# Cross keys and the second cross queries projected for all heads at once and spread within SBUF, first-layer expert weights cut earlier

**Profile.** How to read it: one execution, slowest core, us unless ns; L and a number is a source line. 1 busy time by engine, 2 the same in 40 slices (tenths; PEclk the granted TensorE clock), 3 DMA queues, 4 the chain that set the end, 5 groups by cost and what they waited for, 6 DMA issues and landing times.

```text
span 195.3 us, 3769 instructions
## 1 busy us (share of the span) xinstructions
PE 177.5 (91%) x1282; PEld 128.8 (66%) x1282; DVE 125.0 (64%) x302; ACT 120.8 (62%) x245; POOL 83.4 (43%) x133
## 2 busy tenths in 40 slices
PE   6443899989999988999999999989999999999993
PEld 5333679655584634537455556535999999999993
DVE  2279979985798799999889789334227333221212
ACT  4950357877748762658868688796942896147340
POOL 2067926964697829977968233130001000000000
PEclk9875589999999999999999999999999999999999
DMA  5930018640000001131130000000000000000000
GB/s 106 278 108 0 2 40 262 211 124 27 3 0 0 3 0 40 61 104 55 40 125 28 0 0 3 0 0 3 0 0 5 2 0 3 19 9 3 0 0 27
DMA packets 7506, 8.27 MB, mean 42 GB/s; under 512 B 1208, under 2 KB 4800, under 8 KB 7488
## 3 DMA queue, kind: packets, MB, share of 16 engines
q1 hardware_dynamic: 6784, 7.68, 13.0%
q10 hardware_dynamic: 704, 0.36, 0.9%
HBM read 6.60 MB, written 0.26 MB: 35 GB/s over the span
## 4 chain that ended last, share of the span: by engine, by line
PE 67%; DVE 22%; issue 6%; DMA 1%; ACT 1%; POOL 1%; DVEq 0%; POOLq 0%
PE s L708 38%; PE avp L708 17%; DVE negmax L529 10%; PE misc L708 8%; DVE q_op L578 2%; DMA x_sb<-x_dram 1%; DVE stats L503 1%; PE misc L748 1%; DVE q_rows L551 1%; DVE negmax_parts L538 1%; DVE own_part L561 1%; DVE negmax_parts L537 1%; PE misc L755 1%; PE misc L724 1%; POOL rstd L274 1%
## 5 line engine op out<-in xcount | busy, mean ns | idle before, releaser
L529 DVE TENSOR_REDUCE negmax<-s 128x1 f32<-128x512 f32 (+1 forms) x96 | 60.2, 682 | 6.8 <-PE s L708 6.5
L427 ACT ACTIVATE probs<-s 128x512 f32<-128x512 f32 x96 | 53.6, 594 | 14.6 <-PE s L708 13.7
L312 POOL TENSOR_SCALAR q_op<-negmaxT,col 8x256 fp32r<-8x256 f32 x64 | 31.7, 507 | 17.8 <-ACT negmaxT L415 17.8
L437 ACT ACTIVATE probs<-s,col 128x256 f32<-128x256 f32 x64 | 24.8, 483 | 15.9 <-PE s L708 12.5
L708 PE MATMUL s<-k_cross,q_op 128*128 128x512 f32 x64 | 26.6, 439 | 1.6 <-DVE negmax L529 1.1
L708 PE MATMUL s<-q_op,k_cross 128*128 128x512 f32 x64 | 26.6, 441 | 0.6 <-ACT probs L427 0.5
L367 ACT ACTIVATE flat<-misc,col 128x256 f32<-128x256 f32 (+1 forms) x26 | 13.0, 538 | 15.2 <-PE misc L708 13.7
L274 POOL TENSOR_TENSOR rstd<-veps,mhalf 128x2 f32<-128x2 f32 (+1 forms) x8 | 6.7, 835 | 30.7 <-DVE veps L508 30.6
L708 PE MATMUL s<-k_self,q_op 128*128 128x256 f32 x64 | 14.4, 339 | 5.8 <-DVE k_self L563 5.7
L708 PE MATMUL s<-wT_hi,w_hi 128*128 128x256 f32 x64 | 19.0, 297 | 0.0
L708 PEld LDWEIGHTS s<-k_cross,q_op 128*128 128x128 f32 x64 | 12.0, 188 | 9.7 <-issue 4.1
(11 more groups left out here) (99 smaller groups left out, 291.7 us busy)
## 6 DMA issues: line engine op xcount, KB each, us to landing
w_sb<-w_dram SPq DMA_DIRECT2D x16, 256.0 KB, 3.2
q_op<-q_rows SPq DMA_DIRECT2D x24, 48.0 KB
pw<-proj_dram SPq DMA_DIRECT2D x4, 256.0 KB, 7.4
c_sb<-ctx_in_dram SPq DMA_DIRECT2D x2, 256.0 KB, 8.6
aw<-attn_w_dram SPq DMA_DIRECT2D x1, 256.0 KB, 8.5
out_dram<-x SPq DMA_DIRECT2D x2, 128.0 KB, 1.8
x_sb<-x_dram SPq DMA_DIRECT2D x1, 128.0 KB, 2.8
x_sb<-x_dram ACTq DMA_DIRECT2D x1, 128.0 KB, 7.4
```

The lines of the kernel that those rows point to most:

```text
L312: nc.gpsimd.tensor_scalar(q_op[0:MAX_ROWS, b, groups[gi], j, :], negmaxT[:, u % 2, L * gi:L * (gi + 1)].bitcast(F32), col[0:MAX_ROWS, MAX_ ...
L427: nc.scalar.activation(probs[:, n % NP_TILES, :], s2[:, n % S2_BANKS, :], ACT.Exp, scale=SCALE).then_inc(probs_ready, 1)
L437: last = nc.scalar.activation(probs[:, 2 * (n % 3) + cp, L * q:L * (q + 1)], fc1_ring[f % 4][:, L * q:L * (q + 1)], ACT.Gelu, bias=c(FC1_B ...
L529: nc.vector.tensor_reduce(dst, scores, AXX, ALU.max, negate=True).then_inc(s1_read, 1)
```

**Old kernel.**

| | before |
|---|---|
| time, median of 3 | 197.06 us (196.53 to 198.11) |
| profiled execution, time / span | 197.05 us / 195.3 us |
| TensorE busy (matmuls / weight loads) | 177.5 us / 128.8 us |
| VectorE, ScalarE, GpSimd busy | 125.0, 120.8, 83.4 us |
| mean granted clock of TensorE | 0.965 |
| chain that ended last | PE 67%, DVE 22%, issue 6% |

**Computes.**

```python
q = _ln(latents, sa_ln_g, sa_ln_b)
x = latents + _mha(q, q, sa_in_w, sa_in_b, sa_out_w, sa_out_b)
qc = _ln(x, ca_q_ln_g, ca_q_ln_b)
kv = _ln(tokens, ca_kv_ln_g, ca_kv_ln_b)
x = x + _mha(qc, kv, ca_in_w, ca_in_b, ca_out_w, ca_out_b)
return _fuse_moe(x, moe_ln_g, moe_ln_b, router_w, router_b, e_fc1_w, e_fc1_b, e_fc2_w, e_fc2_b)
```

**Patch.** The four cross-key projections of each batch element (`ck`) become one (`kc`) with weights that are not repeated; the rounded part and the remainder then go to their rows in the strips by SBUF-to-SBUF transfers of 32 partitions each, twelve a projection. The same is done for all cross queries of the second batch element (`cc`); those of the first stay as they were. The edge rows of `k_cross` are filled by two ScalarE instructions (`edges`). The ring `probs` has 11 instead of 12 tiles. Both layers' expert weights load earlier, the first-layer cuts stand earlier in GpSimd's list, and every engine's list of calls is in a new order; the self-attention, the expert layers and all other operations are unchanged.

```diff
-NP_TILES = 12
+NP_TILES = 11
+SPREAD = (("kc", 0), ("kc", 1), ("cc", 1))
+BLOCKS = {"kc": (0, 1, 2), "cc": (0, 2, 1)}
-        pw = sb("pw", [128, 4, G, 128])
+        pw = sb("pw", [128, 3, G, 128])
+        cw = sb("cw", [128, 4, D])
+        low = sb("low", [128, 512], F32R)
...
+            def store(kind, b, k):
+                item, i = (kind, b), BLOCKS[kind][k]
+                n = SPLITS[item]
+                if k == 2:
+                    sp.wait_ge(split_ready, n + 1)
+                else:
+                    sp.wait_ge(part_ready, n + 1)
+                if kind == "kc":
+                    sp.wait_ge(edged[b], 1)
+                else:
+                    sp.wait_ge(s2_full, 16 * (b + 1))
+                for j in range(4):
+                    heads = slice(STRIP * j, STRIP * (j + 1))
+                    to = slice(STRIP * j + MAX_ROWS + DH * i, STRIP * j + MAX_ROWS + DH * (i + 1))
+                    dst = k_cross[to, b] if kind == "kc" else q_op[to, b, :, j, :]
+                    src = (low if k == 2 else part[:, n % STAGES])[heads, 0:width(item)]
+                    sp.dma_start(dst.bitcast(F32), src.bitcast(F32)).then_inc(placed[item][k], 16)
...
-            set_q(0, 0, 1, 0); set_q(0, 0, 1, 1); set_q(0, 0, 1, 2); set_q(0, 0, 1, 3); load_w2(0); load_w2(1); load_w2(2)
+            load_w2(0); load_w2(1); load_w2(2); load_w2(3); load_w2(4); load_w2(5); load_w2(6); load_w2(7); load_w1(0)
+            load_w1(1); set_q(0, 0, 1, 0); set_q(0, 0, 1, 1); set_q(0, 0, 1, 2); set_q(0, 0, 1, 3); load_w1(2)
...
+            add_self_bias(); power("c", 0); norm_context(0, 1); first_parts("sk", 0, 1); power("c", 1); norm_context(1, 1)
+            first_parts("sq", 0, 1); norm_context(1, 0); norm_context(0, 0); first_parts("sq", 1, 0); cut_w1(0)
+            first_parts("sq", 1, 1); first_parts("sk", 1, 0); set_max_rows(0, 0); set_max_rows(0, 1); set_max_rows(0, 2)
+            set_max_rows(0, 3); first_parts("kc", 0); first_parts("sk", 1, 1); first_parts("kc", 1); cut_w1(1)
...
+            def edges(b):
+                act.wait_ge(ld_col, 16)
+                identity(k_cross[:, b].rearrange("p g (a c) -> p (g a) c", c=128), idf[:, :].unsqueeze(1).broadcast_to([128, 16, 128]),
+                         c(EDGE), 0.0).then_inc(edged[b], 1)
...
+                if item in SPREAD:
+                    w = slice(0, width(item))
+                    for n in SPREAD:
+                        if LOWS[n] == LOWS[item] - 1:
+                            dve.wait_ge(placed[n][2], 64)
+                    nc.vector.tensor_tensor(low[:, w], flat[:, j % STAGES, w], part[:, j % STAGES, w].bitcast(F32),
+                                            ALU.subtract).then_inc(split_ready, 1)
+                    return
...
-            norm_latents(0); norm_latents(1); split_direct("sk", 0, 0, 0); context_stats(0); split_direct("sq", 0, 0, 0)
-            split_direct("sk", 0, 0, 1); context_stats(1); split_direct("sq", 0, 0, 1); maxima(0); maxima(1); maxima(2)
+            norm_latents(0); norm_latents(1); split_direct("sq", 0, 0, 0); context_stats(0); split_direct("sq", 0, 0, 1)
+            context_stats(1); split("sk", 0, 1); split_direct("sk", 0, 0, 0); split_direct("sk", 0, 0, 1); maxima(0)
...
-                elif kind == "ck":
-                    _, b, g = item
-                    pe.wait_ge(ld_pw[CK], 16)
-                    wait_read(pe, ("cT", b))
-                    last = mm(m, pw[:, CK, g, :], cT[:, :])
+                elif kind == "kc":
+                    pe.wait_ge(ld_cw, 16)
+                    wait_read(pe, ("cT", item[1]))
+                    last = mm(m, cw[:, CK, :], cT[:, :])
+                elif kind == "cc":
+                    b = item[1]
+                    pe.wait_ge(ld_cw, 16)
+                    wait_read(pe, ("yT", b))
+                    last = mm(m[:, 0:L], cw[:, CQ, :], xT[:, b, :])
...
-            fill("xT", 0); fill("sk", 0, 0); fill("sq", 0, 0); pass1(0); pass1(1); pass1(2); fill("sq", 0, 1); fill("cT", 0)
-            fill("sk", 0, 1); pass1(3); pass1(4); fill("ck", 0, 2); fill("cv", 0); pass1(5); pass1(6); fill("xT", 1)
+            fill("xT", 0); fill("sq", 0, 0); fill("sk", 0, 1); fill("sk", 0, 0); fill("sq", 0, 1); pass1(0); pass1(1)
+            pass1(2); fill("xT", 1); fill("vs", 0); pass1(3); pass1(4); fill("sq", 1, 0); pass1(5); fill("sq", 1, 1)
+            pass1(6); fill("vs", 1); pass1(7); fill("cT", 0); fill("sk", 1, 0); pass1(8); pass1(9); fill("m", 0); pass1(10)
...
```

More of the change, by code:

```diff
@@ L30 @@
 (SA_G, SA_B, CQ_G, CQ_B, CKV_G, CKV_B, MOE_G, MOE_B, SA_BV, CA_BV, LO_Q, LO_K, MAX_ROW) = range(13)
-BIAS = MAX_ROW + 4
-FC1_B = BIAS + 4 * G
+EDGE = MAX_ROW + 4
+BIAS = EDGE + 1
+PLAIN_B = BIAS + 3 * G
+FC1_B = PLAIN_B + 4
 NCOLS = FC1_B + E * NC1
-SK, SQ, CK, CQ = range(4)
+SK, SQ, CQ, CK = range(4)
 SV, SO, CV, CO = range(4)
@@ L45 @@
 S1_BANKS, S2_BANKS = 3, 2
[L49 to L54, removed]
+BANKS = """xT.0 sq.0.0 sk.0.1 sk.0.0 sq.0.1 xT.1 vs.0 sq.1.0 sq.1.1 vs.1 cT.0 sk.1.0 m.0 cv.0 kc.0 cT.1 sk.1.1 kc.1 cv.1
+m.1 m.2 oT.0.0.1 oT.0.0.0 aT.0.0 m.3 op.0.0 yT.0 cq.0.0 cq.0.1 oT.0.1.0 oT.0.1.1 aT.0.1 m.4 op.0.1 yT.1 cc.1 m.5
+m.6 m.7 m.8 oT.1.0.0 m.9 oT.1.0.1 aT.1.0 op.1.0 m.10 wT.0 m.11 rt.0 gT.0 bb.0 oT.1.1.0 oT.1.1.1 aT.1.1 op.1.1
+wT.1 rt.1 gT.1 bb.1"""
+SPLITS = """sk.0.1 sq.0.1 sq.1.0 sq.1.1 sk.1.0 kc.0 sk.1.1 kc.1 cq.0.1 cc.1"""
 NORMS = """x.0 x.1 c.0 c.1 y.0 y.1 w.0 w.1"""
@@ L61, in places, with xattn_moe @@
     return {(kind, *map(int, at)): n for n, (kind, *at) in enumerate(words)}
+SPREAD = (("kc", 0), ("kc", 1), ("cc", 1))
 DIRECT = (("cq", 0, 0), ("sk", 0, 0), ("sq", 0, 0),)
 MISC, SPLITS, NORMS = places(BANKS), places(SPLITS), places(NORMS)
-def xattn_moe(nc, x, ctx_in, proj, attn_w, cols, rows, rb, w1, w2, rw, b2, ident, tri, out):
+BLOCKS = {"kc": (0, 1, 2), "cc": (0, 2, 1)}
+LOWS = {n: k for k, n in enumerate(n for n in SPLITS if n in SPREAD)}
+def xattn_moe(nc, x, ctx_in, proj, plain, attn_w, cols, rows, rb, w1, w2, rw, b2, ident, tri, out):
     with ExitStack() as stack:
@@ L147, in xattn_moe @@
         ld_c = [sem(f"ld_c{b}") for b in range(B)]
-        ld_pw = [sem(f"ld_pw{k}") for k in range(4)]
+        ld_pw = [sem(f"ld_pw{k}") for k in range(3)]
+        ld_cw = sem("ld_cw")
         ld_aw, ld_col, ld_row, ld_rb = sem("ld_aw"), sem("ld_col"), sem("ld_row"), sem("ld_rb")
@@ L168, in xattn_moe @@
         max_rows = sem("max_rows")
+        edged = [sem(f"edged{b}") for b in range(B)]
+        placed = {n: [sem(f"placed_{n[0]}{n[1]}_{k}") for k in range(3)] for n in SPREAD}
         strips = {n: sem(f"strips_{n[0]}{n[1]}{n[2]}") for n in DIRECT}
@@ L175, in xattn_moe @@
         stored = sem("stored")
+        start_up_ready = sem("start_up_ready")
         dve_own = sem("dve_own")
@@ L209, in split_parts, with width @@
         def split_parts(item):
-            kind, b, i = item
-            if kind == "ck":
-                return CK, LO_K, [(slice(0, S), i)], k_cross[:, b, i, :]
+            kind, b, *i = item
+            if kind == "kc":
+                return None, [(slice(0, S), PLAIN_B + CK)], None
+            if kind == "cc":
+                return None, [(slice(0, L), PLAIN_B + CQ)], None
             which, mask, op = {"sk": (SK, LO_K, k_self[:, b]), "sq": (SQ, LO_Q, q_rows), "cq": (CQ, LO_Q, q_rows)}[kind]
-            return (which, mask, [(slice(L * k, L * (k + 1)), 2 * i + k) for k in range(2)],
-                    op[:, 2 * i:2 * i + 2, :].rearrange("p g c -> p (g c)"))
+            return (mask, [(slice(L * k, L * (k + 1)), BIAS + G * which + 2 * i[0] + k) for k in range(2)],
+                    op[:, 2 * i[0]:2 * i[0] + 2, :].rearrange("p g c -> p (g c)"))
+        def width(item):
+            return L if item[0] == "cc" else 512
         block = stack.enter_context(nc.Block())
@@ L289, in first_parts @@
                     pool.wait_ge(ld_col, 16)
-                mask = split_parts(item)[1]
-                nc.gpsimd.tensor_scalar(part[:, j % STAGES, :], flat[:, j % STAGES, :], col[:, mask:mask + 1], 1.0, ALU.mult, ALU.mult
+                before = [n for n in SPREAD if SPLITS[n] == j - STAGES]
+                for n in before:
+                    for k in range(2):
+                        pool.wait_ge(placed[n][k], 64)
+                w = slice(0, width(item))
+                mask = 1.0 if item in SPREAD else col[:, split_parts(item)[0]:split_parts(item)[0] + 1]
+                nc.gpsimd.tensor_scalar(part[:, j % STAGES, w], flat[:, j % STAGES, w], mask, 1.0, ALU.mult, ALU.mult
                                         ).then_inc(part_ready, 1)
@@ new lines, in _ @@
+            zero_max_rows(0, 0); set_max_rows(3, 0); power("y", 0); add_cross_bias(0); set_max_rows(3, 1)
+            set_max_rows(3, 2); set_max_rows(3, 3); cut_w1(4); first_parts("cq", 0, 1); cut_w1(5); zero_max_rows(1, 0)
+            cut_w1(6); cut_w1(7); zero_max_rows(1, 1); set_max_rows(4, 0); set_max_rows(4, 1); power("y", 1)
```

(133 more changed lines are left out.)

129 lines of the change are left out of this document (34 added, 95 removed).

**Predicted.** VectorE and TensorE were taken to alternate as the limit from 30 to 100 us, TensorE in the tail. 197.1 - 5 (saved work) - 0.3 (tail) = 191.8 us, with transfers at nothing and the start plus or minus 1; range 188 to 196.5.

**Outcome.** Run time went up by 1.0%.

The changed kernel takes 199.53 us (median of 20 runs, 196.93 to 201.97) against 196.94 us (20 runs) before; the ratio is 1.0101, 95% interval 1.007 to 1.0133. It is slower by 1%, where 191.8 us had been forecast. The ratio leaves disturbed executions out and the medians don't, so the two differ a little; the profiled execution, 197.28 us with a span of 195.5 us, is one of the faster, and close to the one of the kernel before (197.05 us).

The account below looks back on a forecast made before the run.

Parts of the forecast that it names:

- the 36 new transfers within SBUF: Cross keys and queries: 36 small transfers instead of eight, counted at nothing because keys have ample time before first cross scores.
- The work saved: Fewer cross-key projections and second cross-query fills: TensorE loses 6.6 us, VectorE about 5.2 us, nearly all between 25 and 95 us.
- The start: Resequenced start: first scores wait longer, maxima then run uninterrupted, eighth maximum at about the old time; plus or minus 1 us.
- the tail: End of the kernel, TensorE full: router and gates come a little earlier, 0.3 us gained.
- the 5 us counted on the path: Share of the removed TensorE and VectorE work, nearly all between 25 and 95 us, expected to shorten the kernel: 5 us.
- The named danger: Early expert-weight cuts on busy GpSimd before about 75 us: 6 to 7 of 15.6 us land, about 198 us; slower 0.13.

Follow-up runs that it names:

- the exchange on VectorE: Changed kernel with batch 0's normalised rows put before the split of batch 1's cross keys on VectorE's list; 193.08 us, ratio 0.9827 to the kernel before.

**Why the prediction was wrong.**

The forecast was 191.8 us, 5.3 us faster; the change came out 1% slower, at 199.53 us against 196.94 us.

**The step that failed: the 36 new transfers within SBUF were counted at nothing**, because the cross keys "have ample time before the first cross scores". For the scores that was so: they begin at 67.1 us, and batch 0's last keys landed at 59.1 us. But the transfers have a second party that waits for them. The remainders of both batches go through one buffer, and VectorE may write batch 1's only when batch 0's have left. In the changed kernel that wait took 3.14 us, and VectorE's fixed list has the normalised rows behind it, on which the transposes, the cross-query projections and all cross scores of batch 0 depend. TensorE, whose list is fixed too, idled from 57.3 to 61.1 us; its granted clock then fell to 0.50 (the lower of its two levels, 1.2 GHz) from 61 to 64 us, and sixteen products that had taken 1.05 us took 1.90 us.

**The main cause is that wait, and three separate ways of taking it off the path show so.** With a second buffer and no other edit the kernel took 193.33 us, against 199.09 us for the change itself on the same chip (its two quickest runs of four took 197.22 and 197.85 us) and 197.20 us for the kernel before. With only the normalised rows put ahead of the waiting subtraction on VectorE's list it took 193.08 us; with only the remainders sent earlier in SyncE's queue, 193.68 us (the kernel before on the chip of these two: 196.72 us). In the traces of the first pair the wait is worth 4.1 us of span (195.4 to 191.3 us): 2.4 us at the normalised rows, 4.1 us at the cross queries after the slow clock, and as much at the first expert product (137.36 against 133.26 us). That is what turned the gain into none: the traced execution of the change (197.28 us) is about as long as that of the kernel before (197.05 us). The 1% beyond that lies in executions that weren't traced.

**Why they landed so late.** Batch 0's remainders were ready at 36.2 us but were issued from 48.9 us, mostly behind twelve other moves of 64 KB at about 0.72 us of issue each. From 44 to 50 us, when only these moves were issued, the DMA engines were 0.53 to 0.57 busy and moved 68 to 79 GB/s, so a move took longer (about 0.9 us, an estimate: 64 KB at 70 GB/s) than its issue, and the queue fell behind. Twenty moves at 0.9 us from 36.5 us on come to 54.5 us, with a weight load between them still to add (an estimate); the last landed at 59.1 us, 8 us after it was issued. Sent 7.8 us earlier, they kept nobody waiting; how much of the 8 us is the queue was not measured by itself.

**The work saved was forecast rightly; its worth on the path was put too high.** TensorE lost 5.3 us of busy time (6.6 forecast; 6.9 with two buffers, where that spell of the low clock is gone) and VectorE 5.2 us (5.2 forecast). The start, counted as plus or minus 1 us, gained more: the eighth maximum ended at 27.0 us, not 29.4, and the first sum of batch 0 came 4.5 us earlier. With the wait gone the kernel is 3.9 us faster than before (197.20 to 193.33), where 5.3 us were forecast: 3.1 us at the first expert product (133.26 against 136.34 us), and 0.9 us in the tail behind it, where 0.3 had been forecast. About 1 us of the lead went between the cross queries and the expert layers. Of the 5 us counted on the path, then, 3.1 us were left there; as the start alone had brought 2.4 us, which may in part be work put off, no run separates what the saved projections are worth.

**The named danger was another one, but it stands next in line.** The forecast named GpSimd, loaded with the early cuts, as the strongest way to a slower kernel. It was nearly full, 9.5 to 9.7 of ten from 30 to 60 us, but TensorE waited for its rows of maxima only 0.6 us in all, and with the cuts put back late, beside the exchange on VectorE, the kernel took 195.8 us, 2.7 us more than with the exchange alone. With the early cuts in place and the wait gone it took 193.33 us, so they aren't what took the gain away. That they cost nothing isn't shown: with two buffers the chain that ended last has 19% of GpSimd, four cuts among it, against 1% in the kernel before.

**Open.** The medians of the change and of the run with two buffers differ by 5.8 us (199.09 to 193.33), the profiled executions by 4.1 us. The change's runs spread over 197.2 to 201.4 us on that chip where those with two buffers stay within 0.3 us; only quick executions of the change were profiled, so what the others add, a longer wait or a longer spell of the low clock, was not seen.

**What to carry to other kernels.**

A transfer out of a buffer has two deadlines: its reader's, and that of the next writer of the buffer. Look up both, and what stands behind the writer on its engine's list, before a transfer is called free. Where there is no room for a second buffer, memory that is no longer read may serve (here the context), or an exchange of two neighbours on a list that puts the wait where the engine is idle anyway; and in a queue with fixed order, send first what somebody waits for. Each of the three brought the kernel here from about 199 us to between 193.1 and 193.7 us.

**What the runs showed of the hardware.**

- Moves of 32 rows of 2 KB into 8 rows within SBUF, several in flight, came to 68 to 79 GB/s with the DMA engines 0.53 to 0.57 busy; loads from HBM between 5 and 10 us reached 276 GB/s at 0.87 in the same execution. The Trainium skill ("DMA: Bandwidth & Descriptors", section "Why a DMA increments its semaphore by 16 and not by 1") says that a transfer uses the largest number of engines, up to 16, that divides the slowest dimension of both sides. By that rule these moves, with 32 and 8 rows, use eight of 16, and the busy share of 0.53 to 0.57 agrees.
- An idle stretch of 3.8 us of TensorE, from 57.3 to 61.1 us, was followed by a granted clock of 0.50 from 61 to 64 us, and by 0.91 from 64 to 66 us. With about 1 us of idling at the same place, in the run with two buffers, it stayed at 1.00. So the idling cost more than its length: the lead of that run is 2.4 us at the normalised rows and 4.1 us at the cross queries.
- The spell at the lower level isn't of one length: in the run with the cuts put back late, 3.0 us of idling up to 82.6 us went with a granted clock of 0.50 from 81 to 87 us, twice as long.
